# Pre-norm transformer layer: the second feed-forward product with tokens on the partitions

## What was changed

`f_down` now has the GELU parts of one token block as the stationary operand and w2 (128 columns) as the moving one, so that the output has tokens on the partitions. The bias enters by a product of a matrix `pick` (ones in rows 0 and 64) with the high and low part of b2, repeated four times along the columns. `f_residual` reads the result from PSUM; the copy to `y` and the transposes of it are gone. On VectorE `f_xnt_out` comes ahead of `f_residual`. The parts of b2 are made once, in the first group of the attention.

```diff
             def f_down(c, odd, k):
...
-                last = split_product(pe, f_down_ps[odd][:, :], w_parts(W_F2 + k * P),
-                                     (o_hi[:, k, :], o_lo[:, k, :]), first=k == 0, last=k == HCHUNKS - 1)
+                if k == 0:
+                    if not (isinstance(c, int) and c < 2):
+                        pe.wait_ge(f_out, c - 1)
+                    dst = f_down_ps[odd][:, :].rearrange("p (n d) -> p n d", d=DIM)
+                    pe.matmul(dst, pick[:, :], b2_parts[:, :, :].broadcast_to([P, BLOCKS, DIM]), start=True, stop=False)
+                w, w_low = w_parts(W_F2 + k * P)
+                for b in range(BLOCKS):
+                    cols = slice(b * P, (b + 1) * P)
+                    for own, m in ((o_hi, w), (o_hi, w_low), (o_lo, w)):
+                        last = pe.matmul(f_down_ps[odd][:, cols], own[:, k, cols], m, start=False,
+                                         stop=k == HCHUNKS - 1 and own is o_lo and b == BLOCKS - 1)
...
-            def f_transpose_y(c):
-                pe.wait_ge(f_y, c + 1)
-                if not (isinstance(c, int) and c < 1):
-                    pe.wait_ge(f_out, c)
-                for b in range(BLOCKS):
-                    last = pe.transpose(f_yt_ps[:, b * P:(b + 1) * P], y[:, b * P:(b + 1) * P], ident[:, :])
-                last.then_inc(f_ty, 1)
...
-                    if k == 2 and not (isinstance(c, int) and c < 1):
-                        f_transpose_y(c - 1)
...
-            def f_y_out(c, odd):
-                act.wait_ge(f_m2, c + 1)
-                identity(y[:, :], f_down_ps[odd][:, :], B_F2).then_inc(f_y, 1)
...
+            def b2_and_pick():
+
+                half = slice(HEAD_DIM, P)
+                dve.wait_ge(b2_in, 16)
+                dve.tensor_copy(b2_parts[0:HEAD_DIM, 0, :], b2_rows[0:HEAD_DIM, :])
+                dve.memset(pick_f32[:, :], 0.0).then_inc(b2_high_ready, 1)
+                dve.tensor_copy(b2_high[half, :], b2_rows[half, :]).then_inc(b2_high_ready, 1)
+                dve.wait_ge(b2_high_ready, 2)
+                dve.memset(pick_f32[0:1, :], 1.0)
+                dve.memset(pick_f32[HEAD_DIM:HEAD_DIM + 1, :], 1.0).then_inc(b2_high_ready, 1)
+                low(b2_parts[half, 0, :], b2_rows[half, :], b2_high[half, :])
+                dve.wait_ge(b2_high_ready, 3)
+                dve.tensor_copy(pick[:, :], pick_f32[:, :]).then_inc(b2_ready, 1)
...
-            def f_residual(c):
-                dve.wait_ge(f_ty, c + 1)
-                dve.tensor_tensor(x_group(c), f_yt_ps[:, :], x_group(c), ALU.add).then_inc(f_out, 1)
+            def f_residual(c, odd):
+                dve.wait_ge(f_m2, c + 1)
+                dve.tensor_tensor(x_group(c), f_down_ps[odd][:, :], x_group(c), ALU.add).then_inc(f_out, 1)
...
-                if not (isinstance(c, int) and c < 1):
-                    f_residual(c - 1)
                 if left >= 2:
                     f_xnt_out(c + 2, odd)
+                if not (isinstance(c, int) and c < 1):
+                    f_residual(c - 1, 1 - odd)
```

More of the change, by code:

```diff
@@ L59, with preln_block @@
 PROBS_OFF = ((0, 2 * KEYS[0]), (KEYS[0], 2 * KEYS[0] + KEYS[1]))
-B_QKV, B_1, B_2, B_O, B_F1, B_F2 = 0, 24, 25, 26, 27, 31
-N_BIAS = 32
+B_QKV, B_1, B_2, B_O, B_F1 = 0, 24, 25, 26, 27
+N_BIAS = 31
 W_1, W_2, W_G, W_V, W_O, W_F1, W_F2 = 0, 128, 256, 2304, 3328, 4352, 4864
 N_W = 5376
-def preln_block(nc, x, w1t, w2t, wgt, wot, fw1, fw2, biases, out):
+def preln_block(nc, x, w1t, w2t, wgt, wot, fw1, fw2, biases, b2_row, out):
     ctx = ExitStack()
@@ L80, in preln_block @@
         bias = sb("bias", [P, N_BIAS])
+        b2_rows = sb("b2_rows", [P, DIM])
+        b2_high = sb("b2_high", [P, DIM], F32R)
+        b2_parts = sb("b2_parts", [P, 1, DIM], F32R)
+        pick_f32 = sb("pick_f32", [P, P])
+        pick = sb("pick", [P, P], F32R)
         half_b1 = sb("half_b1", [P, 1])
@@ L131, in preln_block @@
         ring = bank[6:8]
-        f_hid_ps, f_down_ps, f_xt_ps, f_yt_ps = bank[0:4], bank[4:6], bank[6], bank[7]
+        f_hid_ps, f_down_ps, f_xt_ps = bank[0:4], bank[4:6], bank[6]
         x_in, x_1_in, x_rest_in, w12_in, wg_in, wof_in, bias_in = map(
@@ L167, in preln_block @@
         f_g_pool_hi, f_g_pool = sem("f_g_pool_hi"), sem("f_g_pool")
-        f_m2, f_y, f_ty, f_out = sem("f_m2"), sem("f_y"), sem("f_ty"), sem("f_out")
+        f_m2, f_out = sem("f_m2"), sem("f_out")
+        b2_in, b2_high_ready, b2_ready = sem("b2_in"), sem("b2_high_ready"), sem("b2_ready")
         stored = sem("stored")
@@ L277, in _ @@
             sp.dma_start(late_raw[:, W_F2 - W_O:N_W - W_O], fw2).then_inc(wof_in, 16)
+            sp.dma_start(b2_rows[:, :], b2_row.broadcast_to([P, DIM])).then_inc(b2_in, 16)
             load_x(2, GROUPS, x_rest_in)
@@ L663, in _ @@
             pe.wait_ge(o_f32_ready, (end + 1) * PAIRS)
+            pe.wait_ge(b2_ready, 1)
             f_steps(pe, step)
-            f_transpose_y(GROUPS - 1)
         @block.scalar
@@ L803, in step @@
                 elif left:
-                    f_y_out(c - 1, 1 - odd)
                     f_gelu(c + 1, 0)
@@ L809, in step @@
                     f_gelu(c + 1, 2)
-                else:
-                    f_y_out(c - 1, 1 - odd)
                 if left:
@@ L831, in _ @@
             f_steps(act, step)
-            f_y_out(GROUPS - 1, 1)
         @block.vector
@@ L945, in unit @@
                         dve.wait_ge(x_rest_in, 16)
+                if first and u == 5:
+                    b2_and_pick()
                 if u == F_MOMENTS_AT and last:
@@ L1028, in _ @@
             f_steps(dve, step)
-            f_residual(GROUPS - 1)
+            f_residual(GROUPS - 1, 1)
 def kernel(**inputs):
@@ L1054 @@
         "biases": _np.concatenate([columns(a[k]) for k in (
-            "L0_attn_bg", "L0_attn_b1", "L0_attn_b2", "L0_attn_bo", "L0_ffn_b1", "L0_ffn_b2")], axis=1),
+            "L0_attn_bg", "L0_attn_b1", "L0_attn_b2", "L0_attn_bo", "L0_ffn_b1")], axis=1),
+        "b2_row": a["L0_ffn_b2"].reshape(1, dim),
     }
```

## The computation

```python
x = x + _L0_attn_ref(_layernorm(x, axis=-1), ...)
# _L0_ffn_ref, on _layernorm(x):  w1 is 128 x 512, w2 is 512 x 128
h = jax.nn.gelu(jnp.einsum('bse,eh->bsh', x, w1) + b1, approximate=False)
x = x + jnp.einsum('bsh,he->bse', h, w2) + b2
```

## The kernel as it stood

| | before |
|---|---|
| median of 3 runs (lowest, highest) | 1191.63 us (1191.55, 1193.38) |
| profiled execution: time, span | 1192.54 us, 1190.7 us |
| granted TensorE clock, mean | 0.994 |
| busy: TensorE, weight loads, VectorE, ScalarE, GpSimd | 1161.0, 936.8, 962.9, 1028.5, 836.4 us |
| matmul and weight-load instructions | 9588 each |
| in 1105 to 1115 us: TensorE, VectorE, ScalarE, GpSimd busy | 9.79, 9.62, 8.31, 6.03 us |
| copy to `y` (ScalarE, L671, in the last 106 us) | 16 times, mean 684 ns |
| transposes of `y` (TensorE, L628) | 64 times, mean 274 ns; the last four 0.66 us together |
| last wait of TensorE for GpSimd's low part, before the last chunk | 0.98 us |

### Its profile

How to read it: one execution, slowest core, us unless ns; L and a number is a source line. 1 busy time by engine, 2 the same in 40 slices (tenths; PEclk the granted TensorE clock), 3 DMA queues, 4 the chain that set the end, 5 groups by cost and what they waited for, 6 DMA issues and landing times.

```text
span 1190.7 us, 33073 instructions
## 1 busy us (share of the span) xinstructions
PE 1161.0 (98%) x9588; PEld 936.8 (79%) x9588; DVE 962.9 (81%) x3878; ACT 1028.5 (86%) x3030; POOL 836.4 (70%) x1463
## 2 busy tenths in 40 slices
PE   6899999999999999999999999999999999988998
PEld 3788888888888888888888888888788888766776
DVE  4788888888888888888888888888888888857996
ACT  3889989998989998998989998989899898876886
POOL 6577777677677768777777767776877777764653
PEclk8999999999999999999999999999999999998999
DMA  7000000000000000000000000000000000000111
GB/s 234 2 2 2 2 0 0 0 0 0 0 0 0 0 0 0 0 0 0 0 0 0 0 0 0 0 0 0 0 0 0 0 0 2 2 1 9 45 35 54
DMA packets 12354, 11.57 MB, mean 10 GB/s; under 512 B 544, under 2 KB 10016, under 8 KB 12192
## 3 DMA queue, kind: packets, MB, share of 16 engines
q1 hardware_dynamic: 12320, 11.16, 3.1%
HBM read 6.96 MB, written 4.19 MB: 9 GB/s over the span
## 4 chain that ended last, share of the span: by engine, by line
PE 84%; DVE 9%; ACT 3%; issue 2%; POOL 1%; DVEq 0%; POOLq 0%; ACTq 0%
PE bank L535 17%; PE bank L503 16%; PE bank L517 14%; PE bank L176 11%; PE bank L178 10%; PE bank L177 10%; DVE xn L858 2%; PE bank L514 2%; DVE o_lo L840 1%; ACT k_hi L671 1%; DVE k_lo L841 1%; DVE q_lo L841 1%; PE bank L472 1%; DVE stats L846 1%; DVE x_all L1000 1%
## 5 line engine op out<-in xcount | busy, mean ns | idle before, releaser
L326 POOL TENSOR_SCALAR work<-work,inv_sum 128x192 f32<-128x192 f32 (+1 forms) x1024 | 450.5, 466 | 256.3 <-DVE inv_sum L879 254.6
L680 ACT ACTIVATE work<-work,row_min 128x192 f32<-128x192 f32 (+1 forms) x1024 | 482.0, 474 | 35.2 <-DVE row_min L870 32.3
L870 DVE CUSTOM_DVE_ANT_0 work<-bank,mask 128x192 f32<-128x192 f32 (+1 forms) x1024 | 333.3, 386 | 41.4 <-PE bank L503 36.4
L517 PE MATMUL bank<-ident,work 128*128 128x128 f32 x1536 | 244.1, 277 | 1.6 <-DVE row_min L870 1.6
L517 PEld LDWEIGHTS bank<-ident,work 128*128 128x128 f32 x1536 | 181.1, 140 | 54.1 <-issue 19.9
L535 PE MATMUL bank<-work,v 128*64 128x256 f32 (+1 forms) x2048 | 222.0, 359 | 1.5 <-ACT o_f L671 1.5
L680 ACT ACTIVATION_READ_ACCUMULATOR work<-work,row_min 128x1 f32 x1024 | 194.8, 190 | 0.0
L535 PEld LDWEIGHTS bank<-work,v 128*64 128x64 f32 x2048 | 137.3, 136 | 59.9 <-issue 2.6
L337 POOL TENSOR_TENSOR o_lo<-o_f,o_hi 128x512 fp32r<-128x512 f32 x128 | 164.9, 1288 | 10.7
L916 DVE COPY work<-bank 128x384 f32<-128x384 f32 x256 | 138.5, 541 | 24.6 <-PE bank L517 24.0
L503 PE MATMUL bank<-k_hi,q_hi 64*128 64x192 f32 (+1 forms) x1024 | 156.4, 301 | 0.4 <-DVE q_lo L841 0.2
(11 more groups left out here) (113 smaller groups left out, 2382.4 us busy)
## 6 DMA issues: line engine op xcount, KB each, us to landing
out<-x_all SPq DMA_DIRECT2D x16, 256.0 KB, 2.3
work<-in_wgt SPq DMA_DIRECT2D x1, 1536.0 KB, 7.2
x_all<-in_x SPq DMA_DIRECT2D x2, 256.0 KB, 5.2
late_raw<-in_wot SPq DMA_DIRECT2D x1, 512.0 KB, 8.1
late_raw<-in_fw SPq DMA_DIRECT2D x2, 256.0 KB, 8.3
work<-in_w1t SPq DMA_DIRECT2D x1, 64.0 KB, 2.6
work<-in_w2t SPq DMA_DIRECT2D x1, 64.0 KB, 3.6
bias<-in_biases SPq DMA_DIRECT2D x1, 16.0 KB, 3.3
```

The source lines that it names most:

```text
L326: last = pool.tensor_scalar(a, a, inv_sum[:, s % 4, 2 * hd + i:2 * hd + i + 1], 1.0, ALU.mult, ALU.mult)
L517: last = pe.transpose(s_ps[b][hd][:, SEQ * n + P * i:SEQ * n + P * (i + 1)], own[:, at:at + P], ident[:, :])
L680: last = act.activation(a, a, ACT.Exp, bias=row_min[:, s % 4, n:n + 1], scale=-1.0, accum_out=row_sum[:, s % 4, n:n + 1])
L870: last = dve.tensor_tensor_reduce(out=probs[:, s % 4, PROBS_OFF[hd][i]:PROBS_OFF[hd][i] + KEYS[i]], in0=s_ps[s % 2][hd][:, M_OFF[i]:M_OFF[ ...
```

## Expected

TensorE was taken to bound the feed-forward stage at about 8.7 us per group; +2.2 us over 16 groups is +35, less 5.5 for waits and about 3 at the ends: net +26, 1218 us, range 1209 to 1226.

## Timing with the edit

Run time went up by 5.4%.

The changed kernel takes 1256.45 us (median of 4 runs, 1256.22 to 1256.76) against 1192.43 us before: ratio 1.0537, 95% interval 1.0524 to 1.0551, or 64.0 us more. That is well outside the predicted range of 1209 to 1226.

A forecast was written before the change was run, and what follows sets the result against it.

The forecast's parts named there:

- Direction: Whole kernel: the change makes it slower, 1218 us; chances slower 0.92, same 0.03, faster 0.05.
- bound: Feed-forward stage: TensorE and VectorE both nearly full before; after the change TensorE bounds it at about 8.7 us per group.
- The price of a short product: Second feed-forward layer: each 128-column product takes 0.11 us, set by its weight load; 48 replace 12 of 0.23, +2.5 us per group.
- The rivals named beside it: Short products in the feed-forward stage: 0.06 us each with loads overlapped gives 1189 us; 0.23 us each gives about 1310 us.
- TensorE's wait goes: Feed-forward stage: reordering VectorE ends TensorE's wait for the low part of transposed activations; 0.54 us in about ten groups, -5.5 us.
- The period and the sum: Feed-forward group: period about 8.7 us; sum of products +2.5, bias +0.23, transposes -0.44 and about -0.09 behind them: +2.2 us.
- The start of the stage: Ends of the feed-forward stage: last copy and transposes, the wait for GpSimd's last low part and starting idleness give back about 3 us.

## Afterwards

### Why the prediction was wrong

The forecast was slower, 1218 us; it came slower, by 64.0 us instead of 26. Two causes make most of the outcome. The short products cost about 34 us: in a kernel with the change but with seven of its instructions moved behind VectorE's attention loop, putting w2 back as the weights took the time from 1231.9 to 1198.0 us. And about 25 us come from a place where the change computes next to nothing: VectorE's attention loop begins seven instructions later in its program, and each jump back to its start then waits for instructions. With the seven instructions moved behind the loop the kernel took 1231.9 us in place of 1256.4. That second cause was in no term of the prediction, and it is the larger part of the miss.

- **Direction, right; bound, nearly.** The prediction said that TensorE and VectorE are both nearly full in the feed-forward stage and that the change would make TensorE alone the bound, at about 8.7 us a group. With VectorE's old order put back that is what was measured: 8.82 us, without a wait in TensorE's stream. In the changed kernel itself it is 9.22 us, since TensorE waits for VectorE once in a step.
- **The price of a short product, right.** It was taken as 0.11 us from the transposes of 128 columns, as set by the weight load. The short products start 0.11 us apart. With half the moving columns the distance stayed the same: 0.213 us for 64 and for 128 columns, both at the half clock; in the first pair right behind a long product it was less, 0.07 and 0.11 us, so products have no fixed least distance of 0.213 us. The Trainium skill, "TensorE: Matmul & The Clock Gate", section "LDWEIGHTS (loading the stationary operand)", says that a load takes its columns divided by 1.2 in nanoseconds, by estimate 107 for 128 columns; the trace agrees (110 ns at the full clock). Section "Back-to-back issue gap" of the same page of the Trainium skill gives 81 ns per product of 128 columns, by which 48 of them would, as an estimate, be 3.9 us a group; the trace does not agree, and its 5.3 us decides.
- **The rivals named beside it, not seen in the stream.** A short product took neither 0.06 us, with its load hidden, nor 0.23 us. The 0.06 us came only in the first pair of a chunk that follows a long product.
- **"TensorE's wait goes", a step that failed, in three ways.** The prediction gave back 5.5 us for it, 0.54 us in about ten groups. First, the price: 0.54 us was idle time of the weight loads; the products lost 0.37 us. Second, the reason: it was to go because VectorE is reordered, but with the old order put back it was gone as well, since TensorE's longer step leaves VectorE more time: the low part was done 1.9 us ahead of the product that reads it. The reordering bought nothing. Third, the reordering made a new wait. It put the residual behind the low part, which itself waits for the transposes near the end of a step, and the bias product that opens TensorE's next step waits for that residual. The prediction took no account of that wait, which the diff of `f_down` shows. Putting the residual back in front took a step from 9.22 to 8.82 us, and the kernel from 1231.9 to 1227.7 us.
- **The period and the sum did not agree.** The period of 8.7 us a group is near the 8.82 us measured without the new wait. But the sum went from 6.83 us with +2.2 and -0.54, which is 8.49 us. Beside the 0.54 for 0.37 us, it took the transposes with 0.44 us and 0.09 us behind them, where the trace of before has 0.44 us in all.
- **The start of the stage, mis-sized.** In both kernels the clock falls to 1.2 GHz after TensorE's idle times ahead of the stage. Before, the stage ran at it for about 5.7 us (1078.8 to 1084.4), after, for 11.7 us (1103.6 to 1115.3). At half the clock half of that time is lost, so this is 3 us more. The prediction booked a gain of about 3 us at the two ends of the stage instead.
- **The attention, left out: the term that failed most.** The sum had no term outside the feed-forward stage; the seven instructions that make the parts of the bias were not priced at all. Their own work is nothing. But VectorE then stood still for 3.1 to 3.4 us at each of the 13 jumps back of its attention loop, TensorE waited for it (20.7 us in 13 waits), and a loop iteration went from 64.6 to 66.5 us; 13 times 1.9 is 24.7 us, and the feed-forward stage started 24.8 us later. Three runs pin it down: the kernel before with only these instructions (and the load of the bias row) went from 1191.4 to 1216.7 us; the changed kernel with them behind the loop took 24.5 us less; and 60 further instructions ahead of the loop, in an idle stretch, removed the stall as well (1230.7 us). The packets of the instruction queue follow: 83 or 84 with the stall, 18 without. What counts is the place of the loop (306 instructions in the built program), not the work ahead of it. The Trainium skill, "Runtime: NRT & Kernel Launch", section "Instruction fetch mechanics", has the rule: most engines hold 512 instructions, two blocks of 256, and a taken jump to a target outside of them has to fetch before the engine can go on. By that, a loop of 306 fits into two blocks from most starts and reaches into a third from some. That it needs fewer blocks again after 60 more instructions agrees with this. The block borders themselves were not read off, so this last part is argued and not shown.

The three differences are 24.5 us (the loop's place), 33.9 us (short products) and 5.6 us that remain with w2 as the weights again (1198.0 against 1192.4). They add up to 64.0 us because each run is the next one's starting point, so that is no check of its own, and they are good to about 1 us: the kernel before took 1191.4 to 1192.4 us in its three measurements. They are not independent either. In the trace a chunk of 12 short and 3 long products takes 2.04 us where 6 long ones take 1.40, so a group's four chunks cost 2.56 us of TensorE's time; with w2 as the weights again the period fell by 1.91 us only, as TensorE's wait for the late residual grew. That wait is why a step still took 7.31 us against 6.83, 0.48 us more, though TensorE had slightly less work in it than before. This is read from the trace; no run had w2 as the weights and VectorE's old order together, and what the bias products themselves cost was not tried.

Of the 38 us that the prediction missed, 24.5 lie in the attention, 4.3 are the new wait, about 3 the clock at the start of the stage, and by estimate about 2 the wait that was priced at 0.54 in place of 0.37 us (over some eleven steps). The rest, some 4 us, was not taken apart.

### What to carry to other kernels

A few instructions added ahead of a loop can cost nearly as much as the change itself (here 25 us beside 34). Where a loop is long (here 306 instructions), compare the packets of the instruction queue and the idle time by "issue" ahead of the loop's first instruction on each engine before anything else is explained. Swapping the roles of weights and moving operand from 12 products of 512 columns to 48 of 128 trades 0.23 us for 4 times 0.11 us, since each brings its own weight load; it pays only where what it saves (here four transposes, 0.44 us, against 2.5 us) is larger. Two of each three short products use the same block of weights and load it twice in a row; whether one load could serve both was not tried. When an order is changed to end one wait, look for what the moved operation releases, and ask whether the wait would have gone without the new order. Price a wait by the distance between products, not by the idle time of the weight loads.

### What was not expected of the hardware

- Seven instructions on one engine moved its loop so that each of its 13 jumps back cost that engine 3.1 to 3.4 us and the kernel 1.9 us; 60 more instructions cured it.
- With 64 instead of 128 moving columns in the short products TensorE's clock stayed at 1.2 GHz for the whole feed-forward stage (0.50 from 1080 us to the end at 1338.6), with no idle time in its records in 1180 to 1220 us, where the same kernel with 128 columns was back at 2.4 GHz by 1092 us and the changed kernel at 1115 us. Less work took 1340.8 us in place of 1231.9. Why the clock did not rise was not tried.
- At 1.2 GHz a weight load with its short product takes 0.213 us, at 2.4 GHz 0.11 us: the load goes with TensorE's clock.
- Right behind a long product the first two short ones of 128 columns started 0.06 us apart at 2.4 GHz and 0.11 us at 1.2 GHz, half of what the stream takes.
